# A graph layer with routed experts: statistics of the late tiles moved from VectorE to ScalarE, rank products placed between the dense products, six more tiles worked ahead

**Profiler page.** One profiled execution on the slowest core, in us unless ns is written; L12 is line 12 of the kernel. 1 busy time (PEld: TensorE's weight loads), 2 busy tenths in 40 slices (PEclk: granted clock), 3 DMA queues, 4 the chain that ended last, 5 costly groups with the idle time before them and its releaser, 6 DMA issues. The chain is left out here.

```text
span 1260.4 us, 23588 instructions
## 1 busy us (share of the span) xinstructions
PE 1123.4 (89%) x6486; PEld 967.8 (77%) x6486; DVE 915.1 (73%) x2187; ACT 614.3 (49%) x1527; POOL 891.6 (71%) x1013
## 2 busy tenths in 40 slices
PE   4786899999996999879999899981899999999997
PEld 3675777877775777768778787771799999999996
DVE  5583678888873987878788787871577777777775
ACT  3232333333332564556555565550466666666664
POOL 3862666776764678777778878885577777778775
PEclk9887899999998999979899998885899999999999
DMA  9899776776766667665656757530477778787620
GB/s 316 331 348 363 185 156 147 162 177 159 154 140 192 228 183 209 188 193 179 178 191 188 211 169 226 174 97 7 104 134 135 141 131 142 135 137 140 101 35 1
DMA packets 113596, 213.98 MB, mean 170 GB/s; under 512 B 21131, under 2 KB 26251, under 8 KB 113473
## 3 DMA queue, kind: packets, MB, share of 16 engines
q1 hardware_dynamic: 77792, 149.66, 37.2%
q0 software_dynamic: 35680, 62.81, 28.4%
HBM read 126.65 MB, written 99.91 MB: 180 GB/s over the span
## 5 line engine op out<-in xcount | busy, mean ns | idle before, releaser
L1343 PE MATMUL bank<-w_hi,xT_hi 128*128 128x512 f32 x632 | 269.3, 426 | 18.4 <-DVE gate_in L1003 11.9
L1343 PE MATMUL bank<-w_lo,xT_hi 128*128 128x512 f32 x632 | 258.0, 408 | 0.0
L1343 PE MATMUL bank<-w_hi,xT_lo 128*128 128x512 f32 x632 | 258.0, 408 | 0.0
L1496 PE MATMUL bank<-wV_parts,pageT_hi 128*128 x848 | 212.5, 341 | 1.8 <-DVE pageT_lo L948 1.8
L743 POOL DMA_INDIRECT out_rows<-page_out,row_of x106 | 169.3, 1597 | 63.1 <-issue 45.6
L1498 PE MATMUL bank<-wV_parts,pageT_lo 128*128 x848 | 189.6, 224 | 0.0
L1498 PEld LDWEIGHTS bank<-wV_parts,pageT_lo 128*128 128x128 f32 x848 | 164.1, 193 | 0.0
L1496 PEld LDWEIGHTS bank<-wV_parts,pageT_hi 128*128 128x128 f32 x848 | 161.5, 190 | 2.3 <-issue 2.2
L1343 PEld LDWEIGHTS bank<-w_hi,xT_hi 128*128 128x128 f32 x632 | 126.1, 200 | 47.3 <-DVE gate_in L1003 13.6
L1343 PEld LDWEIGHTS bank<-w_hi,xT_lo 128*128 128x128 f32 x632 | 125.7, 199 | 29.0
L1343 PEld LDWEIGHTS bank<-w_lo,xT_hi 128*128 128x128 f32 x632 | 126.3, 200 | 24.5 <-issue 0.5
(11 more groups left out here) (182 smaller groups left out, 2800.9 us busy)
## 6 DMA issues: line engine op xcount, KB each, us to landing
agg<-b_all SPq DMA_DIRECT2D x20, 1024.0 KB, 6.2
xT_in<-in_xT SPq DMA_DIRECT2D x79, 256.0 KB, 3.3
x_in<-in_x SPq DMA_DIRECT2D x79, 256.0 KB, 3.1
agg_in<-agg SPq DMA_DIRECT2D x79, 256.0 KB, 4.3
out_rows<-x SPq DMA_DIRECT2D x79, 256.0 KB, 5.9
lead_rows<-base_gate SPq DMA_DIRECT2D x29, 512.0 KB, 4.1
lead_in<-lead_rows SPq DMA_DIRECT2D x29, 512.0 KB, 5.9
slots<-page_meta SPq DMA_DIRECT2D x1, 4480.0 KB, 25.6
```

The lines of the kernel that those rows point to most:

```text
L1343: last = nc.tensor.matmul(ps, a[:, c, :], b[:, c, :], start=n == 0, stop=n == len(terms) - 1)
L1496: nc.tensor.matmul(out_hi_lo, hi[:, c, :], weights[:, bass.ds(pair[e] * 2 * P, 2 * P)], start=c == 0, stop=False)
```

**Old kernel.**

| | before |
|---|---|
| median of 3 runs | 1256.01 us (1255.41 to 1258.58) |
| the profiled execution | 1262.11 us, its span 1260.4 us |
| busy share of the span | TensorE 89%, VectorE 73%, GpSimd 71%, ScalarE 49% |
| mean granted TensorE clock | 0.939 |
| between 420 and 800 us (turns): busy | TensorE 349.3, VectorE 310.6, GpSimd 296.3, ScalarE 216.8 us; clock 0.94 |
| between 430 and 830 us: small steps | read of an accumulated sum (ScalarE) 0.19 us, scaling it 0.20 us, a_rs (GpSimd) 0.66 us, bn_stats with its aggregate (VectorE) 0.68 + 0.18 us |
| the chain of waits behind the turns | GpSimd's ten clears of page_x 4.66 us (from 863.90 us), then the read of page_meta 8.72 us |

**Reference program.**

```python
def reference(x, src, dst, edge_weight, w1, w2, w3, b1, b2, b3, Wg, W, V, W2):   # x: 10000 x 512, 5000 edges
    n = layernorm(x)
    agg = segment_sum((n @ w1)[dst] * edge_weight[:, None], src, 10000)
    trans, gate = n @ w2 + b2, sigmoid(n @ w3 + b3)
    x = x + trans + gate * (relu(agg + b1) - trans)
    n = layernorm(x)
    topv, topi = top_k(n @ Wg, 2)            # 2 of 8 experts for each row
    share = softmax(topv)
    return x + sum(share[e] * ((silu(n @ W[e]) * (n @ V[e])) @ W2[e]) for e in topi)
```

**Modification.** FIRST goes from 9 to 15, so that 44 tiles instead of 50 are left to the turns, and a new tile is mixed two turns behind its products instead of one (trans gets a third buffer; X1_RING, the ring of mixed tiles, goes from 6 buffers to 5). In the turns the mean and variance of a new tile are no longer bn_stats and bn_aggr on VectorE but two passes of ScalarE, a copy and a square, each with an accumulated sum, and two small scalings, in the old place of a_variance. The rank matmuls go from the end of TensorE's turn, two turns behind the closing of a group, to between the gate product and the transposes, three turns behind. At the start, w3 and w2 are centred and split chunk by chunk. The clears of page_meta and page_x go from GpSimd behind the turns to VectorE, most of them in turn 20. Declarations, the other uses of trans (all now t % 3), renamed waits (wait_parts waits for the low parts of a weight) and most of the context are left out below.

```diff
@@ -15,8 +15,9 @@
 AHEAD_FILLS = 3
-FIRST = 9
-X1_RING = 6
+FIRST = 15
+X1_RING = 5
+EARLY_PAGES = 7
 PAGE_RING = 10
@@ -57,7 +58,9 @@
             now.append(waiting.pop(0))
-        if i > 0:
+        if i > 1:
+            now.append(LEADS + i - 2)
+        if i == TURNS:
             now.append(LEADS + i - 1)
...
@@ -706,13 +724,6 @@
-            pool.wait_ge(w_lo, WOB + 1)
-            nc.gpsimd.memset(page_meta[:, :], 0.0).then_inc(blank_rdy, 1)
-            for i in range(PAGE_RING):
-                nc.gpsimd.memset(page_x[i][:, :], 0.0).then_inc(blank_rdy, 1)
-            pool.wait_ge(blank_rdy, 3)
-            nc.gpsimd.memset(page_meta[:, :].rearrange("p (s f) -> p s f", f=META)[:, :, 0:1],
-                             float(NOWHERE)).then_inc(blank_rdy, 1)
             for q in range(2):
...
@@ -761,6 +772,11 @@
+            def chunks_hi(w):
+                for c in range(C):
+                    act_e.wait_ge(chunk_centred, C * w + c + 1)
+                    nc.scalar.activation(w_parts[w][0][:, c, :], stage[STAGED[w]][:, c, :], ACT.Copy).then_inc(chunk_hi, 1)
@@ -770,6 +786,24 @@
                     after(act_e, a_rstd, t - 1)
+                    if t >= LEADS + 2:
+                        i, n = t % 2, t - LEADS - 1
+                        act_e.wait_ge(x_ld[t % 4], 16 * (t // 4 + 1))
+                        after(act_e, a_step, 3 * n - 3)
+                        act_e.wait_ge(base_rdy, LEADS)
+                        nc.scalar.activation(keep[0][:, :], x_in[t % 4][:, :], ACT.Copy,
+                                             accum_out=a_sum[:, i:i + 1]).then_inc(a_step, 1)
+                        act_e.wait_ge(a_step, 3 * n - 2)
+                        nc.scalar.activation(a_minus_mean[:, i:i + 1], a_sum[:, i:i + 1], ACT.Copy,
+                                             scale=-1.0 / D).then_inc(a_step, 1)
+                        act_e.wait_ge(a_step, 3 * n - 1)
+                        nc.scalar.activation(keep[0][:, :], x_in[t % 4][:, :], ACT.Square, bias=a_minus_mean[:, i:i + 1],
+                                             accum_out=a_ssq[:, i:i + 1]).then_inc(a_step, 1)
+                        act_e.wait_ge(a_step, 3 * n)
+                        nc.scalar.activation(a_ve[i][:, :], a_ssq[:, i:i + 1], ACT.Copy, scale=1.0 / D,
+                                             bias=EPS).then_inc(a_var, 1)
+                        return
                     act_e.wait_ge(a_moments, t + 1)
@@ -788,9 +822,9 @@
             xT_high(0)
-            weight_hi(W3)
+            chunks_hi(W3)
             a_variance(0)
-            weight_hi(W2)
+            chunks_hi(W2)
             a_variance(1)
...
@@ -977,10 +1011,26 @@
                 dve.wait_ge(w_mean, i + 1)
-                mean = (p_gate, p_trans, p_mean, p_mean)[i]
+                mean = p_mean
                 nc.vector.tensor_tensor(stage[STAGED[w]][:, :, :], stage[STAGED[w]][:, :, :],
...
+            def chunk_centre(w, c):
+                nc.vector.tensor_tensor(stage[STAGED[w]][:, c, :], stage[STAGED[w]][:, c, :], p_sumT[w][:, :],
+                                        ALU.subtract).then_inc(chunk_centred, 1)
+            def chunk_low(w, c):
+                hi, lo = w_parts[w]
+                low_part(lo[:, c, :], stage[STAGED[w]][:, c, :], hi[:, c, :], chunk_hi, C * w + c + 1, chunk_lo)
+            def chunks_split(w):
+                dve.wait_ge(w_mean, CENTRED.index(w) + 1)
+                chunk_centre(w, 0)
+                for c in range(1, C):
+                    chunk_centre(w, c)
+                    chunk_low(w, c - 1)
+                chunk_low(w, C - 1)
@@ -1005,12 +1055,12 @@
                 dve.wait_ge(trans_ps, t + 1)
-                if t - 2 < LEADS:
-                    after(dve, kept, t - 1)
+                if t - 3 < LEADS:
+                    after(dve, kept, t - 2)
                 else:
-                    dve.wait_ge(base_rdy, t - 1)
-                    dve.wait_ge(diff_rdy, t - 1 - LEADS)
-                nc.vector.scalar_tensor_tensor(trans[t % 2][:, :], p_trans[:, :], a_rs[t % 2][:, :],
+                    dve.wait_ge(base_rdy, t - 2)
+                    dve.wait_ge(diff_rdy, t - 2 - LEADS)
+                nc.vector.scalar_tensor_tensor(trans[t % 3][:, :], p_trans[:, :], a_rs[t % 2][:, :],
                                                b2_all[:, :], ALU.mult, ALU.add).then_inc(trans_sb, 1)
@@ -1020,14 +1070,12 @@
             chunks_added(W3)
-            centred(W3)
+            xT_low(0)
+            chunks_split(W3)
+            chunks_added(W2)
             a_moments_of(0)
-            chunks_added(W2)
-            weight_lo(W3)
-            xT_low(0)
-            centred(W2)
+            chunks_split(W2)
             a_moments_of(1)
-            weight_lo(W2)
             dve.wait_ge(consts_ld, 32)
@@ -1062,7 +1110,8 @@
                                       p_setup[0:NCLS, (i + 1) * P:(i + 1) * P + 1]).then_inc(setup_done, 1)
-            ahead(6)
+            for t in range(6, FIRST - 2):
+                ahead(t)
...
@@ -1256,8 +1305,17 @@
                 if t < TILES:
-                    a_moments_of(t + 2)
                     trans_bias(t)
+                if i == BLANK_IN:
+                    wait_parts(dve, WOB)
+                    nc.vector.memset(page_meta[:, :], 0.0).then_inc(blank_rdy, 1)
+                    for p in range(EARLY_PAGES):
+                        nc.vector.memset(page_x[p][:, :], 0.0).then_inc(blank_rdy, 1)
+                    dve.wait_ge(blank_rdy, 3)
+                    nc.vector.memset(page_meta[:, :].rearrange("p (s f) -> p s f", f=META)[:, :, 0:1],
+                                     float(NOWHERE)).then_inc(blank_rdy, 1)
+            for p in range(EARLY_PAGES, PAGE_RING):
+                nc.vector.memset(page_x[p][:, :], 0.0).then_inc(blank_rdy, 1)
@@ -1362,12 +1420,17 @@
             pe.wait_ge(memset_done, 8)
-            column_means(W3, p_gate, edge_chunk)
-            column_means(W2, p_trans, edge_chunk)
-            pe.wait_ge(w_lo, W3 + 1)
-            gate_product(0)
-            pe.wait_ge(w_lo, W2 + 1)
-            trans_product(0)
+            column_means(W3, p_sumT[W3], edge_chunk)
+            column_means(W2, p_sumT[W2], edge_chunk)
+            pe.wait_ge(xT_lo, 1)
+            for w, ps, done in ((W3, p_gate, gate_ps), (W2, p_trans, trans_ps)):
+                for c in range(C):
+                    pe.wait_ge(chunk_lo, C * w + c + 1)
+                    for n, (a, b) in enumerate(((0, 0), (0, 1), (1, 0))):
+                        last = nc.tensor.matmul(ps[:, :], xTp[0][a][:, c, :], w_parts[w][b][:, c, :],
+                                                start=c + n == 0, stop=c + n == C + 1)
+                last.then_inc(done, 1)
             for t in range(1, FIRST):
...
@@ -1440,17 +1503,17 @@
                 t = LEADS + i
                 if t < TILES:
                     gate_product(t)
+                for g in closed_in(i - 3):
+                    ranks(g)
                 for b in mixed_in(i - 1):
                     x1_transpose(b)
                 if t < TILES:
                     trans_product(t)
                 for b in mixed_in(i - 1):
                     logits(b)
-                for g in closed_in(i - 2):
-                    ranks(g)
                 if i in MEAN_IN:
                     w = MEAN_IN[i]
-                    after(pe, w_centred, CENTRED.index(w))
+                    after(pe, w_centred, CENTRED.index(w) - CENTRED.index(WVA))
                     column_means(w, p_mean, stage[1 - STAGED[w]][:, 2, :])
...
```

More of the change, by code:

```diff
@@ L181, in gnn_experts_kernel @@
         gate_in = [sb(f"gate_in{i}", [P, D], F32, dense) for i in range(2)]
-        trans = [sb(f"trans{i}", [P, D], F32, dense) for i in range(2)]
+        trans = [sb(f"trans{i}", [P, D], F32, dense) for i in range(3)]
         keep = [sb(f"keep{i}", [P, D], F32, dense) for i in range(2)]
@@ L186, in gnn_experts_kernel @@
         a_mv = [sb(f"a_mv{i}", [P, 2], F32, dense) for i in range(2)]
+        a_sum = sb("a_sum", [P, 2], F32, dense)
+        a_minus_mean = sb("a_minus_mean", [P, 2], F32, dense)
+        a_ssq = sb("a_ssq", [P, 2], F32, dense)
         a_ve = [sb(f"a_ve{i}", [P, 1], F32, dense) for i in range(2)]
@@ L249, in gnn_experts_kernel @@
         w_centred = sem("w_centred")
+        chunk_centred = sem("chunk_centred")
+        chunk_hi = sem("chunk_hi")
+        chunk_lo = sem("chunk_lo")
         w_hi = sem("w_hi")
@@ L258, in gnn_experts_kernel @@
         a_moments = sem("a_moments")
+        a_step = sem("a_step")
         a_var = sem("a_var")
@@ L370, in loads_of, with wait_parts @@
             return sum(2 if v in (WOA, WOB) else C for v in range(w + 1) if STAGED[v] == STAGED[w])
+        def wait_parts(eng, w):
+            if w in (W3, W2):
+                eng.wait_ge(chunk_lo, C * (w + 1))
+            else:
+                eng.wait_ge(w_lo, w - W1 + 1)
```

(25 more changed lines are left out.)

**Forecast.** The prediction took ScalarE and GpSimd to limit the turns. Its terms, -45 us for the turns, +19 for the six tiles and -8 for clears and chunked start, gave -34 us, so 1222 us, range 1197 to 1246 us.

**Outcome.** The edit cost 0.74% of the run time.

The kernel after takes 1266.56 us (median of 4 runs, 1264.76 to 1267.85), against 1257.17 us before on the same chip: a ratio of 1.0074, 95% interval 1.0054 to 1.0095. It is 0.74% slower. The profiled execution of after took 1267.13 us, with a span of 1265.4 us, 5.0 us above the span of before. The remaining 4 us of the 9.4 are not in the traces: the profiled execution of before (1262.11 us) was longer than its median.

A forecast was written before the change was run, and what follows sets the result against it.

The forecast's parts named there:

- Turns of about 410 us: In the turns, 35 with two mixes at 9.7 us and 9 with one at 7.7 us: 45 us less than before.
- The wait of the rank matmuls goes: On TensorE in the turns, the rank matmuls' waits of 20.4 us for counts and 11.9 us for members would go.
- VectorE's relief is worth little, ScalarE and GpSimd limit the turns: In the turns, taking work off VectorE would gain little, because ScalarE and GpSimd set the limit; no size of its own.
- Six tiles ahead for +19 us: Ahead of the turns, six more tiles cost TensorE 31 us, of which 12 us fall into holes under the full DMA.
- the chunked start for -3 us: At the start, centring and splitting weights by chunks would save 3 us, partly lost to the loads.
- The clears leave the chain, -5 us: Behind the turns, the clears would leave the chain and save 5 us.
- The way to be slower: ScalarE's loop in the turns takes 10.9 us through in-order waits, 480 us in all, ending at 1292 us; slower 0.08.

**Why the prediction was wrong.**

The prediction had 1222 us and faster; the kernel became slower, 1266.6 us against 1257.2 us.

**The main cause.** The statistics of a new tile stand at the end of ScalarE's turn, behind the moments (mean and variance) of the mixed tile x1, and there they lengthen two loops at once. One goes between ScalarE and VectorE: ScalarE's xT_hi (the high part of the next tile's transposed input), then VectorE's xT_lo (its low part) and, behind it in VectorE's order, gate_in (the gate's input), then on ScalarE the gate, x1's moments, the statistics, the next xT_hi. The other goes through GpSimd: x1, its moments on ScalarE, the statistics, then on GpSimd a_rs (the new tile's inverse deviation), base_gate and the next x1. With the same statistics moved ahead of the gates, and nothing else changed, the kernel took 1223.7 us, 43 us less than after and 33 us less than before. With the statistics put back on VectorE it took 1244.1 us; with them alone moved to ScalarE in the kernel before, 1289.7 us. So the load on ScalarE is not what costs: the place in its in-order turn is.

The Trainium skill says of this, in "PSUM — Partial Sum Buffer", section "Engine vs sequencer instructions", that the queues of ScalarE, VectorE and GpSimd are strictly first in, first out. The trace agrees: a base_gate on GpSimd stood behind an a_rs that waited 2.34 us, though that a_rs belongs to a tile two turns later and base_gate does not read it.

**Turns of about 410 us.** The prediction named the loop through GpSimd and made it 9.7 us for a turn with two mixes, 7.7 us for one, 45 us less than before in all (with 35 turns of two mixes; by the kernel's list there are 34). Measured from gate to gate: 10.4 and 8.8 us on average, 429.7 us from the first gate to the last, 13.2 us less than before. This is the step that failed and turned the sign: about 32 us of the 45 us were not there. What it missed is the second loop. It added x1's moments and the statistics on ScalarE, but not what stands before them in the same queue: in one turn with two mixes xT_hi 0.63 us, the copy of x1's transpose 1.06 us, a wait of 1.57 us for gate_in, the gate 0.63 us. That turn came to 9.65 us from xT_hi to xT_hi, and ScalarE waited for nothing of GpSimd's in it. The loops are of nearly one length: with only GpSimd's stall at a_rs removed, by taking a_rs one turn later, a turn took 9.81 us and the kernel 1256.1 us, 10 us less than after; with only the next xT_hi taken ahead of the statistics a turn took 9.95 us and the kernel 1259.4 us, 7 us less; with both 9.30 us and 1237.1 us, 29 us less. What makes up the other 13 us to the 1223.7 us with the statistics ahead of the gates was not taken apart; with both edits VectorE's gate_in waited 27.9 us for the later a_rs.

**The wait of the rank matmuls goes.** Only the part for members came true, and the step had no term of its own in the sum. Over the whole span they waited 39.1 us before (25.2 for counts, 13.9 for members) and 25.6 us after (22.6 and 3.0): the wait for members went, that for the counts, which come from GpSimd, stayed. With a_rs taken one turn later they waited 8.6 us for counts, which fits a hold-up by the stall at a_rs; but with the statistics ahead of the gates, where that stall is nearly gone too, they waited 23.8 us, so the cause stays open. With the ranks back at the end of the turn the kernel took 1272.2 us, so the new place is worth about 6 us.

**VectorE's relief is worth little, ScalarE and GpSimd limit the turns.** The direction was right in the kernel as changed: VectorE had 305.0 us busy of 400 instead of 324.3, and the time rose. But it is not worth little as such: once the statistics stood in a place where ScalarE would have waited anyway, they were 20 us better than on VectorE (1223.7 against 1244.1 us).

**Six tiles ahead for +19 us, the chunked start for -3 us.** The turns began 16.2 us later, the sum of the two. Each came out near its size: with only nine tiles ahead in the kernel after, the turns began at 392.9 us, so the six tiles cost 18.4 us and the rest of the change, the chunked start with it, gave 2.2 us. TensorE's holes under the full DMA were filled: between 105 and 120 us it was busy 10.3 us of 15, where before it was 4.8. With only nine tiles ahead the kernel took 1274.9 us, so the move gains 8 us on the whole, by fewer turns.

**The clears leave the chain, -5 us.** GpSimd's clears did leave it (4.66 us), but three late ones are now on VectorE in the chain (1.57 us), and from the last gate to the end of GpSimd's last issue of slots it is 31.5 us instead of 25.4. With the rank matmuls back at the end of the turn this was 30.2 us, so their later place makes up 1.3 us of it; the rest was not taken apart. From the last gate to the first fetch of a page it became 1.7 us longer, where 5 us less was expected.

**The way to be slower** that the prediction named, ScalarE's loop at 10.9 us a turn through its in-order waits for transposes and x1, was the right engine but only in part the right waits: between 410 and 845 us ScalarE waited 62.3 us for gate_in and 43.2 for x1, and 1.9 us for transposes (88.2 before). It made 1292 us of it; at 9.99 us a turn on average the turns already gained too little (13.2 us) to pay for the 16.2 us ahead of them and the longer end. The chance of 0.08 for it was too low.

**What to carry to other kernels.**

When work is moved to an engine with idle time, its place in that engine's order counts more than its length: put it where the engine would wait anyway, and not just ahead of something that another engine already waits for. Add up each in-order engine's whole turn, its waits for answers to its own earlier work included, and not only the loop that one has in mind. When taking away one wait gives little, look whether another wait has grown by as much, and remove both before the idea is dropped.

**What was not expected of the hardware.**

VectorE's xT_lo (the low part, 128x512, both inputs in SBUF) took from 0.68 to 1.81 us in the kernel after, and its mean in the turns (430 to 830 us) went from 1.06 us before to 1.29 us after; the late one at 642.62 us took 1.76 us while GpSimd ran base_gate and x1. In the same stretch gate_in, which reads one such tensor and PSUM, stayed at 0.74 us. The Trainium skill has this in "GPSIMD Engine Reference", section "1. Specifications": GpSimd shares its SBUF interfaces with VectorE, with contention where a VectorE instruction has two SBUF inputs. The trace agrees as far as these two instructions go.

The trace after shows more. For 24 of the 39 xT_lo of this stretch GpSimd was already in a base_gate or an x1 when they began; they took 1.67 us on average, and each ended 0.55 us after that instruction of GpSimd did. The other 15 took 0.69 us; in two of them a base_gate began a little later, and it was the base_gate that took 1.79 us, where its median is 1.27 us. So the one that began first held off the other. In 21 of the 24 it was a base_gate: with the statistics just ahead of xT_hi, a_rs with base_gate and xT_hi with xT_lo follow at nearly the same time. xT_lo stands in the loop between ScalarE and VectorE, so 0.24 us more on average than before may cost some 10 us over 43 turns, an estimate from the means of the two traces. It is not the main cause: with xT_hi taken ahead of the statistics the mean of xT_lo was 0.77 us, and the kernel still took 1259.4 us. With the statistics ahead of the gates it was 1.04 us.
